# Down's product and the decoder's product spread over the four column tiles of TensorE; another order of the last steps

## The chip, the cores and the metric

The kernel runs on one core of a Trainium2 chip, and the metric is the device time of one execution in microseconds (us). The engines of the core run side by side: TensorE (PE; its loads of weights are shown as PEld), VectorE (DVE), ScalarE (ACT), GpSimd (POOL) and SyncE (SP, which here only starts DMAs). Each takes its instructions in the order of its own program, and they wait for one another on semaphores. All data are float32. TensorE writes its products into PSUM, of which this kernel uses eight banks of 128 partitions x 512 numbers: `ps_h`, `ps_f`, `ps_1`, `ps_k` and the four of `ps_g` (called `ps_s`, `ps_t`, `ps_a`, `ps_l`).

A product whose result has at most 32 rows needs only 32 of the array's 128 columns. Which 32 columns it takes follows from the PSUM partitions that it writes (0 to 31, 32 to 63, 64 to 95, 96 to 127). These are the four column tiles, and the profile shows such a product as 128*32.

## The reference

Four layers with residuals, for each of 32 samples `b` with its own `cond` vector of 128 numbers; `x` is 256 positions x 256 features:

```
# layer 0, adapter with 64 hidden units; dg, db, ug, ub = cond @ gamma or beta
down = relu(x @ (down_project * dg + db))
x = x + (down @ (up_project * ug + ub) + x)
# layer 1, modulated linear
x = x + clip(((x * style1) @ W1.T) * demod1 + bias, -256, 256)
# layer 2, attention among the 16 heads of one position, q = k = v = kx
kx = modulated_linear(x);  A = softmax(kx @ kx.T / 4);  x = x + modulated_linear(A @ kx)
# layer 3, decoder of rank K = 30
U = (cond @ W_dec + b_dec).reshape(257, 30);  param = U @ V
x = x + x @ param[:256] + param[256]
```

Layer 3 is computed as two products: r = x3 @ U[:256] + U[256] (30 numbers for each position), and r @ V.

## The kernel before, in words

Features lie on partitions, in two chunks of 128 (`C = 2`); a sample's 256 positions (`S`, tokens) are the moving columns. Samples are worked on in a skewed pipeline. Step `i` does layer 0 and `l1` of sample i+4, `key` of i+3, `scores` of i+1, attention's second product, its turning and the output projection of i, and layer 3 of i-2. TensorE's program of a steady step is: `down_and_l3_in(i+4, i-2)`, `scores(i+1)`, `up_and_l3_out(i+4, i-2)`, `attend(i)`, `key(i+3)`, `turn(i)`, `l1(i+4)`, `out_proj(i)`. Nothing schedules this: for every engine the order is written out by hand, `fill` for steps -4 to -1, `step` for 0 to 28, and a list of calls for what is left of samples 27 to 31.

The place of the change is `down_and_l3_in` (lines 364 to 390). Down's result has 64 rows (`HID`): two products per chunk (L382), in tiles 0 and 1. The decoder's first product has 30 rows: one product per chunk (L387), in tile 2 (`LOW`, partitions 64 to 93). All move 256 columns and write the bank `ps_h`; tile 3 has none of them. A float32 product is run as two passes, each with its own load of weights, so L382 stands for eight passes a step and L387 for four. Then `relu` (L693, ScalarE) makes `hid` of down's rows, `r` (L1109 on VectorE in the steps, L738 on ScalarE in the last ones) adds the bias to the decoder's rows and makes `rr`, and `up_and_l3_out` multiplies both on (L403 into `ps_f`, L411 into `ps_l`).

Other lines that are spoken of: `scores` L448 and `attend` L461 (32 products of 64 columns, all four tiles in turn), `key` L436, `turn` L470 (transposes of `on`, which VectorE's L1100 makes), `l1` L424, `out_proj` L493; ScalarE: `put_parameters` L650, `mask_probs` L708, `make_wo` L680 and L687; GpSimd: `make_x2` L842, `make_wk` L868, `probs` L854, `make_x3` L861. `l3_in(b)` and `l3_out(b)` are the two layer-3 products alone, in the last steps.

## Time and profile before

| | |
|---|---|
| median of 3 runs | 359.6 us (358.88 to 359.93) |
| the profiled execution | 359.43 us, of which span 357.6 us |
| PE busy | 343.8 us, 96% of the span |
| DVE, ACT, POOL busy | 287.2, 263.3, 256.3 us |
| granted clock of TensorE, mean | 0.998 of full speed |

The span is what lies between the first and the last instruction; 1.8 us of the execution lie outside it. Busy time counts an engine as busy while any of its instructions runs, so products that run side by side in different tiles count once. The times of matmuls in a timeline are the pass from entering the array to the modelled end of its result, longer than the gap to the next pass of the same tile.

### The profile page before, as it was taken

What the parts mean: (1) busy time and instruction counts of PE and PEld (TensorE: products, weight loads), DVE (VectorE), ACT (ScalarE), POOL (GpSimd) and SP (SyncE); (2) the same over time, 40 slices, a digit from 0 to 9 for tenths busy, and PEclk for the clock granted to TensorE, in tenths of its full rate; (3) what the DMA queues carried; (4) which work ended last, traced back from release to release, by engine and by line L of the source; (5) the groups of instructions that cost most, each with busy time, mean ns of one, the idle gap of its engine ahead of it and who ended that gap; (6) DMA issues with size and microseconds to landing.
All of it is one profiled execution on the core that took longest, in us unless ns stands there. A gap on an engine that the chain in (4) does not pass through costs nothing.

```text
span 357.6 us, 14862 instructions
## 1 busy us (share of the span) xinstructions
PE 343.8 (96%) x5714; PEld 268.9 (75%) x5714; DVE 287.2 (80%) x458; ACT 263.3 (74%) x566; POOL 256.3 (72%) x289
## 2 busy tenths in 40 slices
PE   3999989999999999999999999999999999997996
PEld 3565767778878888888888788888887888886663
DVE  0579888978888898888888888988888888887852
ACT  1834876877787787788777877877887778785861
POOL 6645598878777788777887877787778887852310
PEclk9999999999999999999999999999999999999999
DMA  7984456355666665646465666565555657334312
GB/s 215 338 310 134 156 188 188 115 157 194 201 187 183 195 185 164 204 134 219 163 183 187 189 198 192 172 207 179 163 163 159 206 172 209 111 99 125 117 53 88
DMA packets 45640, 62.60 MB, mean 175 GB/s; under 512 B 6892, under 2 KB 24042, under 8 KB 45578
## 3 DMA queue, kind: packets, MB, share of 16 engines
q1 hardware_dynamic: 40298, 50.23, 46.4%
q10 hardware_dynamic: 5280, 11.49, 8.6%
q8 instruction: 46, 0.75, 0.9%
q14 instruction: 16, 0.13, 0.1%
HBM read 36.41 MB, written 16.89 MB: 149 GB/s over the span
## 4 chain that ended last, share of the span: by engine, by line
PE 86%; DVE 5%; issue 3%; DMA 2%; POOL 2%; ACT 1%; SPq 0%; DVEq 0%; POOLq 0%
PE ps_k L436 16%; PE ps_k L493 15%; PE ps L424 14%; PE ps_g L461 9%; PE ps_g L448 8%; PE ps_f L403 8%; PE ps_h L382 7%; PE ps_g L470 4%; PE ps_g L411 2%; PE ps_h L387 1%; DMA bc<-rows_dram 1%; DMA cols<-columns 1%; DVE su L1100 1%; PE ps_h L303 1%; DVE ct L1062 1%
## 5 line engine op out<-in xcount | busy, mean ns | idle before, releaser
L854 POOL TENSOR_TENSOR su<-su,sinv 128x512 f32<-128x512 f32 x32 | 33.6, 1049 | 44.4 <-DVE sinv L1089 44.3
L436 PE MATMUL ps_k<-wk,x 128*128 128x256 f32 x256 | 63.7, 392 | 0.4 <-POOL x L842 0.3
L700 ACT ACTIVATE y<-ps,cols,pa 128x256 f32<-128x256 f32 x64 | 32.7, 561 | 39.7 <-PE ps L424 39.6
L424 PE MATMUL ps<-x,w 128*128 128x256 f32 x256 | 60.7, 380 | 0.0
L493 PE MATMUL ps_k<-su,wo 128*128 128x256 f32 x244 | 58.2, 380 | 0.1
L842 POOL TENSOR_TENSOR x<-x,yc 128x512 f32<-128x512 f32 x32 | 41.0, 1282 | 23.9 <-DVE yc L1048 23.9
L436 PEld LDWEIGHTS ps_k<-wk,x 128*128 128x128 f32 x256 | 46.0, 189 | 9.2 <-issue 1.5
L493 PEld LDWEIGHTS ps_k<-su,wo 128*128 128x128 f32 x244 | 46.0, 190 | 7.5 <-issue 0.9
L424 PEld LDWEIGHTS ps<-x,w 128*128 128x128 f32 x256 | 46.3, 190 | 6.1 <-issue 1.0
L448 PE MATMUL ps_g<-bk,km 128*32 128x64 f32 x2048 | 44.4, 220 | 0.4 <-issue 0.4
L708 ACT ACTIVATE am<-pt,pair 128x512 f32<-128x512 f32 x64 | 42.5, 715 | 1.3 <-DVE pt L1094 1.2
L641 ACT ACTIVATE km<-ct,odd 128x512 f32<-128x512 f32 x64 | 42.2, 707 | 0.0
L448 PEld LDWEIGHTS ps_g<-bk,km 128*32 128x32 f32 x2048 | 37.4, 109 | 5.5 <-issue 0.6
L461 PEld LDWEIGHTS ps_g<-bv,am 128*32 128x32 f32 x2048 | 30.3, 110 | 10.7 <-issue 10.6
L1100 DVE STREAM_TRANSPOSE su<-ps_g 128x512 f32<-128x512 f32 x32 | 34.2, 1068 | 4.3 <-PE ps_g L461 2.4
L411 PE MATMUL ps_g<-rr,vms 34*128 34x256 f32 x128 | 36.1, 402 | 0.6 <-ACT rr L738 0.6
L403 PE MATMUL ps_f<-hid,wu 64*128 64x256 f32 x128 | 35.9, 401 | 0.4 <-issue 0.3
L387 PE MATMUL ps_h<-x,pb 128*30 128x256 f32 x128 | 33.5, 384 | 2.3 <-issue 2.3
L461 PE MATMUL ps_g<-bv,am 128*32 128x64 f32 x2048 | 35.6, 221 | 0.1
L868 POOL TENSOR_TENSOR wk<-w3s,bc 128x512 f32<-128x512 f32 x28 | 35.6, 1273 | 0.0
L382 PE MATMUL ps_h<-xin,wd 128*32 128x256 f32 x256 | 33.9, 385 | 0.0
L861 POOL TENSOR_TENSOR x<-x,su 128x512 f32<-128x512 f32 x30 | 32.7, 1090 | 1.4 <-ACT su L729 1.4
(124 smaller groups left out, 694.8 us busy)
## 6 DMA issues: line engine op xcount, KB each, us to landing
bc<-rows_dram SPq DMA_DIRECT2D x30, 448.0 KB, 4.4
xin<-xT SPq DMA_DIRECT2D x32, 256.0 KB, 2.9
v_dram<-vt SPq DMA_DIRECT2D x32, 256.0 KB, 2.2
bv<-v_dram SPq DMA_DIRECT2D x128, 64.0 KB, 2.2
bk<-ct SPq DMA_DIRECT2D x126, 64.0 KB
outT<-su ACTq DMA_DIRECT2D x27, 256.0 KB, 3.5
su<-wdec ACTq DMA_DIRECT2D x7, 480.0 KB, 5.1
outT<-su SPq DMA_DIRECT2D x4, 256.0 KB, 3.2
```

The lines of the kernel that those rows point to most:

```text
L382: mm = pe.matmul(ps_h[32 * n:32 * n + 32, 0:S], wd[:, c, 32 * n:32 * n + 32], xin[:, par, c * S:(c + 1) * S], start=(c == 0), stop=(c == C ...
L403: mm = pe.matmul(ps_f[:, c * S:(c + 1) * S], wu[:, c * P:(c + 1) * P], hid[:, :], start=True, stop=True, skip_group_check=True)
L411: mm = pe.matmul((ps_t if last and c == 1 else ps_l)[:, c * S:(c + 1) * S], vms[LOWP, c * P:(c + 1) * P], rr[LOWP, :], start=True, stop=Tr ...
L424: mm = pe.matmul(ps_1[:, o * S:(o + 1) * S], w1[:, c, o * P:(o + 1) * P], x1[:, c * S:(c + 1) * S], start=(c == 0), stop=(c == C - 1), ski ...
L436: mm = pe.matmul(ps_k[:, a * D:(a + 1) * D], x2[:, slot, c * S + a * P:c * S + (a + 1) * P], wk[:, par, c, :], start=(c == 0), stop=(c == ...
L448: mm = pe.matmul(ps_s[32 * c:32 * c + 32, m * NQ * H:(m + 1) * NQ * H], km[:, 2 * H * g:2 * H * (g + 1)], bk[:, slot, :, H * g:H * g + H], ...
L461: mm = pe.matmul(ps_a[32 * q:32 * q + 32, m * NC * DH:(m + 1) * NC * DH], am[:, 2 * H * g:2 * H * (g + 1)], bv[:, slot, :, DH * v:DH * v + ...
L493: mm = pe.matmul(outs[o][:, o * S:(o + 1) * S], wo[:, par, c, o * P:(o + 1) * P], turned[:, c * S:(c + 1) * S], start=(c == 0), stop=(c == ...
L641: ins = act.activation(km[:, :].rearrange("p (u x h) -> p x u h", x=2, h=H)[:, x], ct[:, :].rearrange("p (u h) -> p u h", h=H), ACT.Copy, ...
L708: ins = act.activation(am[:, :].rearrange("p (u x h) -> p x u h", x=2, h=H)[:, x], pt[:, :].rearrange("p (u h) -> p u h", h=H), ACT.Copy, ...
L842: pool.tensor_tensor(x2[:, slot, :], x1[:, :], yc[:, :], ALU.add).then_inc(x2_ready, 1)
L1100: dve.transpose(on.rearrange("p (r h d) -> p d r h", r=2, h=H), ps_a.rearrange("p (m c d) -> p d c m", c=NC, d=DH)).then_inc(on_ready, 1)
```

## The change

1. Down and the decoder's first product are cut so that the four tiles have equally many columns. From sample 6 on, down's two products of a chunk move only tokens 0 to 191 in tiles 0 and 1 (`TOP`); the other 64 tokens are made in tiles 2 and 3 (`BOTTOM`, partitions 64 to 127). The decoder's product is cut into two times 128 tokens, in tile 2 (`LOW`) and tile 3 (`LAST_Q`), and writes `ps_f`, up's bank, as long as a down product is in the same step, else `ps_h`. Samples 0 to 4 have no decoder's product beside them: down is cut 128 to 128. Sample 5 stays whole.
2. `relu` and `r` therefore become two instructions each, and the decoder's last bias row (`PB_ULAST`) is kept on the partitions of `LAST_Q` too (one more small DMA and one more small product at the start).
3. Before the decoder's product TensorE also waits for `x1` of the sample before, since `ps_f` is read for it.
4. In a step ScalarE runs `relu` ahead of `put_parameters`. In step 0 TensorE runs `l1` ahead of `turn`, and the decoder's set-up ahead of the output projection.
5. In the last steps all four engines have a new order (TensorE's is shown in rows below; VectorE transposes the last values, `turn_values(31)`, after `softmax_shift(30)` instead of in step 28, and `turn_attended` of samples 29 and 30 ahead of more of the softmax work of the next one), and GpSimd instead of ScalarE multiplies the last three output weights (`make_wo`).

```diff
@@ -134,6 +134,9 @@
         LOW, LOWP = slice(HID, HID + K), slice(HID, HID + KP)
+        LAST_Q = slice(HID + 32, HID + 32 + K)
+        TOP, BOTTOM = slice(0, HID), slice(HID, P)
         ld_cond, ld_w3, ld_small = sem("ld_cond"), sem("ld_w3"), sem("ld_small")
         ld_gamma, ld_wdec = sem("ld_gamma"), [sem("ld_wdec0"), sem("ld_wdec1")]
...
@@ -203,6 +206,14 @@
         def has(b):
             return not isinstance(b, int) or 0 <= b < B
+        def split(b):
+            if isinstance(b, int) and b < 6:
+                return S if b == 5 else P
+            return S - HID
         def steps(eng, step):
@@ -215,6 +226,11 @@
             for i in range(LAST, B - 3):
                 step(i, i % UNROLL)
+        def l3_bank(b):
+            return ps_f if has(b + 6) else ps_h
         block = ctx.enter_context(nc.Block())
         @block.sync
...
@@ -353,13 +369,31 @@
                 mm.then_inc(dec_done, 1)
             def decoder_last():
-                pe.matmul(ps_h[LOW, 0:B], wds[:, D * K:(D + 1) * K], cond[:, :], start=True, stop=True,
-                          skip_group_check=True).then_inc(su_pe, 1)
+                for rows in (LOW, LAST_Q):
+                    mm = pe.matmul(ps_h[rows, 0:B], wds[:, D * K:(D + 1) * K], cond[:, :], start=True, stop=True,
+                                   skip_group_check=True)
+                mm.then_inc(su_pe, 1)
             def last_row(b):
                 return min(b, B - 1) if isinstance(b, int) else b
+            def down_part(b, par, c, rows, tokens):
+                for n in range(HID // 32):
+                    mm = pe.matmul(ps_h[rows.start + 32 * n:rows.start + 32 * n + 32, tokens], wd[:, c, 32 * n:32 * n + 32],
+                                   xin[:, par, c * S + tokens.start:c * S + tokens.stop],
+                                   start=(c == 0), stop=(c == C - 1), skip_group_check=True)
+                return mm
+            def l3_part(b3, slot, c):
+                for n, rows in enumerate((LOW, LAST_Q)):
+                    mm = pe.matmul(l3_bank(b3)[rows, 0:P], pb[:, slot, PB_U + c * K:PB_U + (c + 1) * K],
+                                   x3[:, slot, c * S + n * P:c * S + (n + 1) * P],
+                                   start=(c == 0), stop=(c == C - 1), skip_group_check=True)
+                if c == C - 1:
+                    mm.then_inc(r_done, 1)
             def down_and_l3_in(b, par, b3, slot):
                 if has(b):
@@ -374,20 +408,22 @@
                     else:
                         after(pe, x3_ready, b3)
                     after(pe, rr_ready, b3 - 1)
+                    if has(b):
+                        after(pe, x1_ready, b - 1)
+                at = split(b)
+                if has(b):
+                    down_part(b, par, 0, TOP, slice(0, at))
                 for c in range(C):
                     if last and c == 1:
                         after(pe, x3_ready, b3)
-                    if has(b):
-                        for n in range(HID // 32):
-                            mm = pe.matmul(ps_h[32 * n:32 * n + 32, 0:S], wd[:, c, 32 * n:32 * n + 32], xin[:, par, c * S:(c + 1) * S],
-                                           start=(c == 0), stop=(c == C - 1), skip_group_check=True)
-                        if c == C - 1:
-                            mm.then_inc(down_done, 1)
                     if has(b3):
-                        mm = pe.matmul(ps_h[LOW, 0:S], pb[:, slot, PB_U + c * K:PB_U + (c + 1) * K], x3[:, slot, c * S:(c + 1) * S],
-                                       start=(c == 0), stop=(c == C - 1), skip_group_check=True)
-                        if c == C - 1:
-                            mm.then_inc(r_done, 1)
+                        l3_part(b3, slot, c)
+                if has(b):
+                    mm = down_part(b, par, 1, TOP, slice(0, at))
+                    if at < S:
+                        for c in range(C):
+                            mm = down_part(b, par, c, BOTTOM, slice(at, S))
+                    mm.then_inc(down_done, 1)
             def up_and_l3_out(b, b3):
@@ -542,16 +578,17 @@
                     attend(i, j % 2)
                 if has(i + 3):
                     key(i + 3, (j + 3) % UNROLL, (j + 1) % 2)
+                if i == 0:
+                    l1(i + 4)
                 if has(i):
                     turn(i)
-                if has(i + 4):
+                if i == 0:
+                    decoder(1)
+                    decoder_last()
+                if has(i + 4) and i > 0:
                     l1(i + 4)
                 if i < B - 4:
                     out_proj(i, j % 2)
-                if i == 0:
-                    after(pe, on_ready, 0)
-                    decoder(1)
-                    decoder_last()
             for i in range(-4, 0):
                 fill(i, i % UNROLL)
...
@@ -674,10 +711,13 @@
                 act.wait_ge(su_dve, SU_LAST)
                 act.copy(pb[:, 0, PB_ULAST:], pb_all[:, 0, PB_ULAST:]).then_inc(pb_ready, 1)
-            def make_wo(b, par):
+            def put_output_parameters(b, par):
                 after(act, r_done, b - 2)
                 after(act, rr_ready, b - 2)
                 act.copy(pb[:, par, :], pb_all[:, bass.ds(b, 1), :].rearrange("p o n -> p (o n)")).then_inc(pb_ready, 1)
+            def make_wo(b, par):
+                put_output_parameters(b, par)
                 after(act, pb_ready, b)
                 after(act, o_done, b - 2)
                 scale_wo(par)
@@ -690,7 +730,11 @@
             def relu(b):
                 after(act, down_done, b)
                 after(act, up_done, b - 1)
-                act.activation(hid[:, :], ps_h[0:HID, 0:S], ACT.Relu).then_inc(hid_ready, 1)
+                at = split(b)
+                ins = act.activation(hid[:, 0:at], ps_h[TOP, 0:at], ACT.Relu)
+                if at < S:
+                    ins = act.activation(hid[:, at:S], ps_h[BOTTOM, at:S], ACT.Relu)
+                ins.then_inc(hid_ready, 1)
             def y(b):
                 after(act, l1_done, b)
...
@@ -769,8 +815,8 @@
                 if isinstance(i, int) and i == B:
                     z(i - 1, (j + 1) % 2)
                 if has(i + 4):
+                    relu(i + 4)
                     put_parameters(i + 4)
-                    relu(i + 4)
                 if isinstance(i, int) and i == 0:
                     mask_probs(0)
                 if has(i - 1) and not late:
@@ -808,21 +854,21 @@
             for a in range(2):
                 part = slice(64 + a, P, 2)
                 act.dma_start(bk[part, slot, 2 + a, :], ct[part, :]).then_inc(bk_in[slot], 16)
+            exp(B - 2)
             r(B - 5, (B - 5) % 2)
             mask_keys(B - 1)
-            exp(B - 2)
+            put_output_parameters(B - 3, (B - 3) % 2)
             z(B - 4, (B - 4) % 2)
-            make_wo(B - 3, (B - 3) % 2)
+            mask_probs(B - 2)
+            take_turned(B - 3)
             exp(B - 1)
-            take_turned(B - 3)
-            mask_probs(B - 2)
             r(B - 4, (B - 4) % 2)
+            put_output_parameters(B - 2, (B - 2) % 2)
             z(B - 3, (B - 3) % 2)
             mask_probs(B - 1)
-            make_wo(B - 2, (B - 2) % 2)
             take_turned(B - 2)
             r(B - 3, (B - 3) % 2)
-            make_wo(B - 1, (B - 1) % 2)
+            put_output_parameters(B - 1, (B - 1) % 2)
             take_turned(B - 1)
             r(B - 2, (B - 2) % 2)
             r(B - 1, (B - 1) % 2)
@@ -930,10 +976,20 @@
             pool.memset(bv[:, :, :, :], 0.0).then_inc(zero_v, 1)
             steps(pool, step)
+            def make_wo(b, par):
+                after(pool, pb_ready, b)
+                after(pool, o_done, b - 2)
+                pool.tensor_tensor(wo[:, par, :, :], wos[:, :, :], pb[:, par, PB_STYLEO:PB_STYLEO + C].unsqueeze(2).to_broadcast([P, C, D]),
+                                   ALU.mult).then_inc(wo_ready, 1)
             probs(B - 2)
+            make_wo(B - 3, (B - 3) % 2)
             make_x3(B - 4, (B - 4) % UNROLL, (B - 4) % 2)
             probs(B - 1)
+            make_wo(B - 2, (B - 2) % 2)
             make_x3(B - 3, (B - 3) % UNROLL, (B - 3) % 2)
+            make_wo(B - 1, (B - 1) % 2)
         @block.vector
         def _(dve):
...
@@ -1106,7 +1164,9 @@
                 after(dve, l3_done, b - 1)
                 if isinstance(b, int) and b == 0:
                     dve.wait_ge(zero_m, 3)
-                dve.tensor_scalar(rr[LOW, :], ps_h[LOW, 0:S], pb[LOW, par, PB_ULAST:PB_ULAST + 1], None, ALU.add).then_inc(rr_ready, 1)
+                for n, rows in enumerate((LOW, LAST_Q)):
+                    ins = dve.tensor_scalar(rr[LOW, n * P:(n + 1) * P], l3_bank(b)[rows, 0:P], pb[rows, par, PB_ULAST:PB_ULAST + 1], None, ALU.add)
+                ins.then_inc(rr_ready, 1)
             def make_out(b, par):
                 after(dve, l3_done, b)
```

TensorE, a steady step, before, from the end of one output projection:

```order
L493 MATMUL ps_k<-su,wo 128x256 x4
L382 MATMUL ps_h<-xin,wd 32x256 x2
L387 MATMUL ps_h<-x,pb 30x256
L382 MATMUL ps_h<-xin,wd 32x256 x2
L387 MATMUL ps_h<-x,pb 30x256
L448 MATMUL ps_g<-bk,km 32x64 x32
```

The same place in the change (L385 is down, L392 the decoder's product):

```order
L529 MATMUL ps_k<-su,wo 128x256 x4
L385 MATMUL ps_h<-xin,wd 32x192 x2
L392 MATMUL ps_f<-x,pb 30x128 x4
L385 MATMUL ps_h<-xin,wd 32x192 x2
L385 MATMUL ps_h<-xin,wd 32x64 x4
L484 MATMUL ps_g<-bk,km 32x64 x32
```

Six products have become twelve shorter ones; scores follow as before.

TensorE, the last steps, before, from the turning of sample 28 on (L470 turning, L387 decoder's first product, L448 scores, L493 output projection, L461 attention's second product, L411 decoder's second product):

```order
L470 MATMUL ps_g<-idn,su 128x128 x4
L387 MATMUL ps_h<-x,pb 30x256 x2
L448 MATMUL ps_g<-bk,km 32x64 x32
L493 MATMUL ps_k<-su,wo 128x256 x4
L461 MATMUL ps_g<-bv,am 32x64 x32
L448 MATMUL ps_g<-bk,km 32x64 x32
L411 MATMUL ps_g<-rr,vms 128x256 x2
L470 MATMUL ps_g<-idn,su 128x128 x4
L387 MATMUL ps_h<-x,pb 30x256 x2
L493 MATMUL ps_k<-su,wo 128x256 x4
L461 MATMUL ps_g<-bv,am 32x64 x32
```

The same place in the change (L506, L392, L484, L529, L497, L447 in the same sense):

```order
L506 MATMUL ps_g<-idn,su 128x128 x4
L484 MATMUL ps_g<-bk,km 32x64 x32
L529 MATMUL ps_k<-su,wo 128x256 x4
L392 MATMUL ps_h<-x,pb 30x128 x4
L497 MATMUL ps_g<-bv,am 32x64 x32
L447 MATMUL ps_g<-rr,vms 128x256 x2
L484 MATMUL ps_g<-bk,km 32x64 x32
L506 MATMUL ps_g<-idn,su 128x128 x4
L497 MATMUL ps_g<-bv,am 32x64 x32
L392 MATMUL ps_h<-x,pb 30x128 x4
L529 MATMUL ps_k<-su,wo 128x256 x4
```

The scores of sample 30 and the output projection of 28 now stand ahead of the decoder's product of sample 27, and the attention product of sample 30 ahead of that of 28.

GpSimd, the last instructions, before:

```order
L854 TENSOR_TENSOR su<-su,sinv 128x512
L861 TENSOR_TENSOR x<-x,su 128x512
L854 TENSOR_TENSOR su<-su,sinv 128x512
L861 TENSOR_TENSOR x<-x,su 128x512
L50 UNCONDITIONAL_BRANCH
```

In the change:

```order
L900 TENSOR_TENSOR su<-su,sinv 128x512
L983 TENSOR_TENSOR wo<-w3s,pb 128x512
L907 TENSOR_TENSOR x<-x,su 128x512
L900 TENSOR_TENSOR su<-su,sinv 128x512
L983 TENSOR_TENSOR wo<-w3s,pb 128x512
L907 TENSOR_TENSOR x<-x,su 128x512
L983 TENSOR_TENSOR wo<-w3s,pb 128x512
L50 UNCONDITIONAL_BRANCH
```

Three multiplications of output weights (L983) have come between `probs` and `make_x3`.

## Rows read from the trace of the kernel before

**Rows 1.** The page: busy time, share of the span, instructions of each engine.

```profile
PE 343.8 (96%) x5714; PEld 268.9 (75%) x5714; DVE 287.2 (80%) x458; ACT 263.3 (74%) x566; POOL 256.3 (72%) x289
```

**Rows 2.** The page: the chain that ended last, by engine.

```profile
PE 86%; DVE 5%; issue 3%; DMA 2%; POOL 2%; ACT 1%; SPq 0%; DVEq 0%; POOLq 0%
```

**Rows 3.** Three stretches: length, then busy time of each engine, clock, DMA.

```profile
20.00:64.00 44.00, 42.26 (x527) 30.56 (x526) 37.60 (x63) 28.35 (x63) 29.95 (x34) 1.00 0.56 182
94.50:310.50 216.00, 215.93 (x3874) 174.93 (x3873) 184.10 (x288) 173.49 (x376) 174.56 (x198) 1.00 0.59 181
310.50:357.60 47.10, 40.92 (x729) 29.93 (x728) 31.36 (x52) 28.46 (x59) 13.26 (x12) 0.98 0.30 97
```

**Rows 4.** Timeline of TensorE, a steady step: start, us, instruction.

```profile
153.46 0.41 PE L382 MATMUL ps_h<-xin,wd 128*32 128x256 f32 x2
153.47 0.40 PE L387 MATMUL ps_h<-x,pb 128*30 128x256 f32 x1
...
153.93 0.30 PE L448 MATMUL ps_g<-bk,km 128*32 128x64 f32 x2
154.13 0.39 PE L382 MATMUL ps_h<-xin,wd 128*32 128x256 f32 x2
...
154.34 1.07 PE L448 MATMUL ps_g<-bk,km 128*32 128x64 f32 x62
155.34 0.48 PE L403 MATMUL ps_f<-hid,wu 64*128 64x256 f32 x1
```

**Rows 5.** Timeline of TensorE, a step without a down product.

```profile
320.30 0.40 PE L387 MATMUL ps_h<-x,pb 128*30 128x256 f32 x1
320.31 0.31 PE L448 MATMUL ps_g<-bk,km 128*32 128x64 f32 x4
320.54 0.59 PE L387 MATMUL ps_h<-x,pb 128*30 128x256 f32 x2
320.76 0.31 PE L448 MATMUL ps_g<-bk,km 128*32 128x64 f32 x6
```

**Rows 6.** Timeline of the other engines beside rows 4 (in brackets: idle before).

```profile
153.34 0.38 DVE L1048 TENSOR_SCALAR yc<-y 128x512 f32<-128x512 f32 x1
...
153.80 1.28 POOL L842 TENSOR_TENSOR x<-x,yc 128x512 f32<-128x512 f32 x1 [0.41 <-DVE yc L1048]
...
153.97 0.19 ACT L650 COPY pa<-pa_all 128x6 f32 x1
...
154.56 0.38 ACT L693 ACTIVATE hid<-ps_h 64x256 f32<-64x256 f32 x1 [0.40 <-PE ps_h L382]
154.60 0.48 DVE L1109 TENSOR_SCALAR rr<-ps_h,pb 30x256 f32<-30x256 f32 x1 [0.89 <-PE ps_h L387]
154.84 1.00 ACT L729 ACTIVATE su<-ps_k,cols,pb 128x256 f32<-128x256 f32 x2
155.03 1.27 POOL L868 TENSOR_TENSOR wk<-w3s,bc 128x512 f32<-128x512 f32 x1
```

**Rows 7.** TensorE's waits from 10 to 64 us: total, times, longest.

```profile
PE ps_g L470 <- DVE su L1100: 0.9, 1, 0.9
```

**Rows 8.** Timeline of VectorE at the end of the start.

```profile
62.35 0.73 DVE L1094 STREAM_TRANSPOSE pt<-su 128x512 f32<-128x512 f32 x1 [0.85 <-POOL su L854]
...
65.36 0.48 DVE L1109 TENSOR_SCALAR rr<-ps_h,pb 30x256 f32<-30x256 f32 x1
```

**Rows 9.** Timeline of GpSimd, last steps.

```profile
327.42 1.09 POOL L861 TENSOR_TENSOR x<-x,su 128x512 f32<-128x512 f32 x1
```

**Rows 10.** Timeline of TensorE, last steps.

```profile
328.61 0.38 PE L387 MATMUL ps_h<-x,pb 128*30 128x256 f32 x1 [1.92 <-issue]
...
342.31 1.26 PE L461 MATMUL ps_g<-bv,am 128*32 128x64 f32 x64
...
348.10 1.05 PE L387 MATMUL ps_h<-x,pb 128*30 128x256 f32 x4
...
353.67 1.13 PE L411 MATMUL ps_g<-rr,vms 34*128 34x256 f32 x4 [0.56 <-ACT rr L738]
```

More of the change, by code:

```diff
@@ L1011, in decoder_last @@
                 dve.wait_ge(su_pe, SP_LAST)
[L1012 removed]
+                for rows in (LOW, LAST_Q):
+                    ins = dve.tensor_scalar(pb_all[rows, :, PB_ULAST], ps_h[rows, 0:B], bdl[rows, 0:1], None, ALU.add)
+                setup(ins)
                 assert count[0] == SU_LAST
```

27 lines of the change are left out of this document (15 added, 12 removed).

## The prediction

> **What bounds the kernel now.** I read the page's busy shares first, then the chain, then three stretches of time, and last the timelines of one step and of the end. TensorE is busy 96% of the span, the next engine 80% [rows 1], and 86% of the chain that ended last is TensorE's own work [rows 2]. The stretches tell where that holds [rows 3]. From 94.5 to 310.5 us TensorE is busy 215.93 of 216.00 us. These are 22 steps, so 216.0 / 22 = 9.82 us each, in which VectorE works 184.10 / 22 = 8.37 us and ScalarE and GpSimd about 7.9 us. There only less TensorE work makes the kernel faster. From 20 to 64 us TensorE looks nearly full too (42.26 of 44), but the others form a chain beside it (below). At the end TensorE is busy 40.92 of 47.10 us: 6.2 us of waiting that another order may win.
>
> **Down and the decoder's product, a steady step.** The block lasts from 153.46 to the scores' main group at 154.34, 0.88 us [rows 4]. In it tiles 0, 1 and 2 run four passes of 256 columns each, the three tiles side by side (L387 starts 0.01 us behind L382), while tile 3 is empty but for the first scores product at 153.93. The last passes start at 154.13 and the next group at 154.34, so one pass of 256 columns takes 0.215 us. The first takes 0.024 us longer (154.34 - 153.46 - 4 x 0.215, rounded). The change leaves tiles 0 and 1 four passes of 192 columns, 4 x 0.161 = 0.645 us. Tiles 2 and 3 get four passes of 128 for the decoder, 4 x 0.108 = 0.43 us, and four of 64 for down's rest. A pass of 64 has a price in the scores: 16 passes per tile from 154.34 to 155.34, changeover to the next shape included, thus at most 0.0625 us; in proportion to columns it would be 0.054. I take 0.056, as most of that changeover is at the end. Tiles 2 and 3 need 0.43 + 4 x 0.056 = 0.654 us. The block is then 0.024 + 0.654 = 0.68 us, a gain of 0.20 us a step. With 0.0625 it would be 0.18, and with no loss at all 0.88 - 0.75 x 0.86 - 0.024 = 0.21.
>
> Does the order of the twelve products allow this? The scores' passes of tiles 0 and 1 start at 320.31 [rows 5], beside a decoder's pass in tile 2 and ahead of its later passes, though they stand behind all of them in the program. So each tile works off its own queue. The six scores passes at 320.76, when the second decoder product has come to run, say how far: a tile holds the product that runs and one more, and only a third one for it blocks what is behind. In the new order (top, decoder, decoder, top, bottom, bottom) the decoder's second products wait behind the first ones, top's second ones behind their first at 0.32 us, and bottom's are taken in at 0.22 and 0.43 us, before tiles 2 and 3 are empty. No tile runs dry. The same rows show two banks, `ps_h` and `ps_g`, written at once, as `ps_f` and `ps_h` now are.
>
> The six products more would cost something if a product had a fixed price. The scores show none worth counting: 32 products in 1.0 us over four tiles are 0.125 us each, where 2 x 0.054 is their columns' share [rows 4]. The Trainium skill, "TensorEngine Tiling (Array Packing)", section Performance Considerations, speaks against this change: each matmul has some 60 cycles of overhead, and one should not take the tiling factor from a dimension that is already small. As an estimate from that page, 25 ns added to each of the four extra passes of tiles 2 and 3 is 0.10 us a step, and the block would gain 0.10 instead of 0.20. The measured 0.0625 us per pass leaves at most 9 ns for it.
>
> Blocks with 192 columns are those of samples 6 to 31, 26 of them. The first still stands behind the start's chain, so 25 x 0.20 = **5.0 us**.
>
> **Who must keep up.** `relu` becomes two instructions. ScalarE starts it 0.05 us after down's last pass is done, it takes 0.38 us, and the next instruction starts 0.28 us after it [rows 6]; `up` starts at 155.34. Two parts of 192 and 64 columns take about 0.23 + 0.22 = 0.45 us where 0.38 stood. The hidden rows are there at 155.01 in old times and `up` comes at 155.34, so 0.33 of slack remain. `r` becomes two of 128 columns: about 0.6 us for 0.48. But the decoder's product is now ready 0.4 us earlier in the block, and VectorE has idled 0.89 us before it [rows 6], so `rr` comes earlier than now. VectorE's work per step rises to about 8.5 us against a step of 9.6. Putting `relu` ahead of `put_parameters` moves the copy of `pa` from 0.51 us after the block's start to about 1.25, ready at 1.45. GpSimd's multiplication that needs it starts at 155.03, 1.57 after the block's start, as it follows `make_x2` (153.80 + 1.28). That is covered, by 0.1 us only; were it late, GpSimd's own idle 0.41 us a step takes it up first. ScalarE's `z` starts as late as before. The added wait for `x1` costs nothing: `l1` of that sample has already waited for it on the same engine. So nothing comes between, and 0.20 a step stays.
>
> **The start.** Down of samples 0 to 4 is halved (four passes of 128 columns instead of 256, 0.43 us less each), and `l1` now fills the 0.9 us in which `turn` waited [rows 7]. Together that is up to 3.0 us of TensorE. But VectorE waits 0.85 us for GpSimd at 62.35 and then works without a pause up to `rr` at 65.36 [rows 8], which the first joint `up` waits for. That chain comes from the first samples' set-up, the decoder's transposes and its biases on GpSimd, not from down. I count 0.25 us, from `x1` and `rr` a little earlier. The bounds are -0.2 (longer `relu` and `r`) and 3.0; I stay near the chain, since it has no down product in it.
>
> **The end.** TensorE waits 1.92 us at 328.61 for `x3` of sample 27, which GpSimd makes at 327.42 to 328.51 [rows 9, 10]. Now the scores of 30 and the projection of 28 come first and cover that. I followed the new order by hand with the durations of the old instructions: attention of 30 at 335.8 (it stood at 339.4), projection of 29 at 337.3 (337.5), attention of 31 at 341.6 instead of 342.31 [rows 10], since ScalarE makes `z` and the probabilities' mask for it right before. From there each decoder's product on the path is halved: four passes of 256 columns were 0.98 us from 348.10 to the next, now about 0.5. The last decoder's product comes at 350.1 instead of 352.06, the last `r` is 0.15 us longer, and the last L411 at 351.4 instead of 353.67: **2.3 us**. GpSimd's three multiplications of output weights have no row here; the nearest is L868, same shape and kind, 1.27 us [rows 6]. They delay `x3` of 28 and 29 to about 335.9 and 341.5, just ahead of their use. Bounds: the shorter products alone, 3 x 0.45 - 4 x 0.15 = 0.8, and 3.5 if TensorE waited nowhere.
>
> **Sum.** 0.25 + 5.0 + 2.3 = 7.55 us. From the profiled execution 359.43 - 7.55 = 351.9; the median of the runs shown is 0.17 higher, and from it I forecast 352.1 us.
>
> **Rivals.** *Half the block's gain*: short passes or loads of weights cost more than in the scores. 0.10 a step, 25 x 0.10 + 2.55 = 5.05, time 354.6. For it: 64 columns is the shortest pass here; against it, they run at full rate [rows 4]. Chance 0.10. *The end gives only the shorter products*: a new wait (`x3` behind the output weights on GpSimd) replaces each old one. 359.6 - 5.25 - 0.8 = 353.6, chance 0.10. *TensorE's time goes to another wait in each step*: the two-part `relu` comes after the scores. Then the steps stay at 9.8 and only start and end gain, 357.1. It would need 0.33 us more than I found. Chance 0.05. *It doesn't do what it says*, and within 0.3% (1.1 us, about what a measurement of this kernel can tell from no change) nothing is seen: 0.03. *Slower*: the passes start in the order of the program, across tiles. Then a product's second pass holds up the next tile's first; the list of lengths 0.161, 0.108 and 0.056 walked in order ends at 1.36 us, with the 0.024 the block is 1.38, 0.50 a step more. 359.6 + 12.5 - 2.55 = 369.6. It turns slower once the block lasts over 0.88 + 2.55 / 25 = 0.98 us. Against it: passes overtake [rows 5], and under that rule three tiles couldn't start within 0.01 us [rows 4]. Chance 0.04. The Trainium skill states such a rule in "TensorE: Matmul & The Clock Gate", section The mechanism: matmuls start and end strictly in program order. The trace here disagrees, with scores at 320.31 ahead of a decoder's pass at 320.54.
>
> The forecast itself has 0.68, with a range of its own of 350.8 to 353.4 (0.18 to 0.21 a step, end 1.5 to 3.0). For 8 in 10 I take 350.2 to 354.7. Faster 0.93, same 0.03, slower 0.04.
>
> **What would show it.** In the new profile: steady steps of 9.62 us; 0.68 us from the first L385 to the scores' main group; TensorE still busy in all of 94 to 306 us; no idle before L439; `rr` ended before the scores end; the start of sample 6's `up` at about 65.9; the last L447 at 353.67 - 7.55 = 346.1. Wrong would be waits of TensorE on `hid` or `rr` in each step, a block of over 0.75 us, or idle time in the end above 3 us.

## The result, and the profile after

| | before | after |
|---|---|---|
| median, us (lowest to highest) | 359.27 (358.27 to 361.7), 19 runs | 357.47 (356.15 to 359.58), 19 runs |
| ratio, 95% interval | | 0.995 (0.9937 to 0.9962) |
| the profiled execution, us | 359.43 | 356.87 |

The change makes the kernel 0.5% faster, where 2.1% were forecast and the range began at 1.4%. Each step of the sum can be read off the profiled executions:

| stretch | before, us | after, us | gain | forecast |
|---|---|---|---|---|
| start of the span to sample 6's block (down and scores) | 64.21 | 66.10 | -1.89 | 0.25 |
| sample 6's block to sample 31's, 25 steps | 246.29 | 243.80 | 2.49 | 5.0 |
| sample 31's block to the end of the span | 47.12 | 44.81 | 2.31 | 2.3 |

The end came as forecast, the steps gave half, and the start lost. The page of the changed kernel (its row on busy time, and the chain by engine):

```profile
PE 338.2 (95%) x6092; PEld 274.7 (77%) x6092; DVE 293.7 (83%) x486; ACT 267.1 (75%) x596; POOL 260.5 (73%) x292
...
PE 79%; POOL 6%; issue 6%; DMA 3%; DVE 2%; ACT 1%; ACTq 0%; SPq 0%; POOLq 0%; DVEq 0%
```

TensorE's busy time fell from 343.8 to 338.2 us [rows 1], and the chain shows 6% "issue" for 3% before [rows 2]: time in which TensorE waits for nothing that the profile shows. Four stretches of the changed kernel (length, busy time of PE, PEld, DVE, ACT and POOL, clock, DMA share, GB/s):

```profile
20.00:66.10 46.10, 43.27 (x563) 31.72 (x561) 38.25 (x64) 29.01 (x68) 30.70 (x36) 0.96 0.55 180
95.88:240.12 144.24, 144.24 (x2821) 121.56 (x2821) 128.73 (x211) 120.79 (x271) 119.70 (x135) 1.00 0.60 186
240.12:309.90 69.78, 68.23 (x1318) 57.05 (x1317) 60.26 (x99) 56.62 (x128) 55.87 (x63) 1.00 0.56 176
309.90:354.70 44.80, 38.55 (x765) 30.13 (x764) 32.34 (x54) 27.17 (x59) 16.45 (x15) 0.96 0.32 102
```

In the second row TensorE is never idle, and its 15 steps take 144.24 / 15 = 9.62 us, undisturbed ones 9.60. In the third it is idle 1.55 us, and in the first the mean clock is 0.96, which was 1.00 [rows 3]. The block of a steady step in TensorE's timeline:

```profile
240.12 0.36 PE L385 MATMUL ps_h<-xin,wd 128*32 128x192 f32 x2
240.13 0.41 PE L392 MATMUL ps_f<-x,pb 128*30 128x128 f32 x4
...
240.59 0.39 PE L385 MATMUL ps_h<-xin,wd 128*32 128x64 f32 x10
240.79 1.08 PE L484 MATMUL ps_g<-bk,km 128*32 128x64 f32 x64
```

240.12 to 240.79 is 0.67 us, as worked out from [rows 4]. And this is one of the places where the steps' gain went, again TensorE's timeline, three steps later:

```profile
270.64 1.08 PE L484 MATMUL ps_g<-bk,km 128*32 128x64 f32 x64
273.17 0.45 PE L439 MATMUL ps_f<-hid,wu 64*128 64x256 f32 x1 [1.44 <-issue]
```

`hid` was finished at 271.48 and `rr` at 271.38, and `up` starts at 273.17. Nothing that it needs is late. From sample 6 to 31 the stretch is 243.80 - 25 x 9.603 = 3.7 us longer than undisturbed steps would be, almost all of it by such idle times (some 0.2 us is sample 6's `up`, which waits for `rr`). Before this excess was 246.29 - 25 x 9.802 = 1.2 us.

**What the idle times have in common.** TensorE's instructions come by a DMA queue of their own. The page's rows on it, of before and of after:

```profile
q8 instruction: 46, 0.75, 0.9%
```

```profile
q8 instruction: 49, 0.80, 0.9%
```

These are packets of 16 KB. TensorE's stream has 11,867 instructions before and 12,623 after (two for each of a float32 product's two passes, and the waits that stand as instructions), and 256 x 46 = 11,776, 256 x 49 = 12,544: a packet is 256 instructions. The Trainium skill, "Advanced Engine Details and Errata", section ISA Cache, says that a cache line holds 16 KB or 256 instructions; that agrees. In the steady steps almost every unexplained gap lies at the 193rd to 200th instruction, counted from the trace's first and modulo 256 (the remainder of a division by 256), and work goes on 2.15 to 3.0 us after a packet of this queue has started. So I took it that an end of a packet costs time where it falls in a dense stretch: scores and attention issue 195 instructions in 2.4 us, while the widest products take 7 us for as many. A steady step had 366 instructions and has 390. Where no row is shown, the length of a gap is given from the start of one pass to the start of the next, some 0.2 us more than the idle time of a row (1.66 us for the 1.44 above).

### The profile page after: what moved, and what is told of

Same layout as the page of the kernel before. It is cut to its first block, busy times and chain, and to the rows that moved or that the text cites. A ratio compares the mean times of both kernels' runs of the same rounds, so it can differ in the third digit from the quotient of the medians.

```text
span 354.7 us, 15677 instructions
## 1 busy us (share of the span) xinstructions
PE 338.2 (95%) x6092; PEld 274.7 (77%) x6092; DVE 293.7 (83%) x486; ACT 267.1 (75%) x596; POOL 260.5 (73%) x292
## 4 chain that ended last, share of the span: by engine, by line
PE 79%; POOL 6%; issue 6%; DMA 3%; DVE 2%; ACT 1%; ACTq 0%; SPq 0%; POOLq 0%; DVEq 0%
PE ps_k L472 15%; PE ps_k L529 14%; PE ps L460 13%; PE ps_g L497 9%; PE ps_f L439 8%; PE ps_g L484 7%; PE ps_h L385 5%; PE ps_g L506 4%; PE ps_g L447 2%; DMA bc<-rows_dram 1%; DMA rows_dram<-su 1%; POOL pb_all L894 1%; DMA cols<-columns 1%; PE ps_f L392 1%; POOL su L900 1%
## 5 line engine op out<-in xcount | busy, mean ns | idle before, releaser
L472 PE MATMUL ps_k<-wk,x 128*128 128x256 f32 x256 | 65.1, 398 | 0.3 <-issue 0.3
L529 PE MATMUL ps_k<-su,wo 128*128 128x256 f32 x244 | 58.3, 380 | 0.0
L472 PEld LDWEIGHTS ps_k<-wk,x 128*128 128x128 f32 x256 | 47.0, 193 | 9.7 <-issue 1.7
L529 PEld LDWEIGHTS ps_k<-su,wo 128*128 128x128 f32 x244 | 45.9, 190 | 6.9 <-issue 0.4
L497 PEld LDWEIGHTS ps_g<-bv,am 128*32 128x32 f32 x2048 | 30.7, 110 | 12.4 <-issue 12.4
L447 PE MATMUL ps_g<-rr,vms 34*128 34x256 f32 x128 | 36.8, 407 | 1.9 <-ACT rr L783 1.9
L497 PE MATMUL ps_g<-bv,am 128*32 128x64 f32 x2048 | 36.0, 221 | 2.0 <-issue 1.9
L484 PE MATMUL ps_g<-bk,km 128*32 128x64 f32 x2048 | 35.7, 219 | 0.7 <-issue 0.4
L484 PEld LDWEIGHTS ps_g<-bk,km 128*32 128x32 f32 x2048 | 34.3, 110 | 1.5 <-issue 0.8
L1127 DVE STREAM_TRANSPOSE vt<-kx 128x512 f32<-128x512 f32 x32 | 32.9, 1029 | 0.0
L1120 DVE STREAM_TRANSPOSE ct<-kx 128x512 f32<-128x512 f32 x32 | 32.5, 1017 | 0.1
```

What stands on the lines that cost most here:

```text
L447: mm = pe.matmul((ps_t if last and c == 1 else ps_l)[:, c * S:(c + 1) * S], vms[LOWP, c * P:(c + 1) * P], rr[LOWP, :], start=True, stop=Tr ...
L472: mm = pe.matmul(ps_k[:, a * D:(a + 1) * D], x2[:, slot, c * S + a * P:c * S + (a + 1) * P], wk[:, par, c, :], start=(c == 0), stop=(c == ...
L484: mm = pe.matmul(ps_s[32 * c:32 * c + 32, m * NQ * H:(m + 1) * NQ * H], km[:, 2 * H * g:2 * H * (g + 1)], bk[:, slot, :, H * g:H * g + H], ...
L497: mm = pe.matmul(ps_a[32 * q:32 * q + 32, m * NC * DH:(m + 1) * NC * DH], am[:, 2 * H * g:2 * H * (g + 1)], bv[:, slot, :, DH * v:DH * v + ...
L529: mm = pe.matmul(outs[o][:, o * S:(o + 1) * S], wo[:, par, c, o * P:(o + 1) * P], turned[:, c * S:(c + 1) * S], start=(c == 0), stop=(c == ...
```

## The experiments

Beside each median stands that of the kernel before on the same chip. The last columns are from the profiled execution: when sample 6's block starts, from there to sample 31's, and from there to the end.

| kernel | median, us | before | ratio (95%) | block 6 | 6 to 31 | end |
|---|---|---|---|---|---|---|
| before | 359.27 | | | 64.21 | 246.29 | 47.12 |
| after | 357.47 | 359.27 | 0.995 (0.9937 to 0.9962) | 66.10 | 243.80 | 44.81 |
| e1 after again | 356.07 | 359.3 | 0.9911 (0.988 to 0.9943) | 66.59 | 241.89 | 45.49 |
| e2 early down whole | 355.08 | 359.3 | 0.9885 (0.9867 to 0.9902) | 64.72 | 243.66 | 46.27 |
| e3 four tiles alone | 357.98 | 359.3 | 0.9956 (0.9929 to 0.9984) | 65.82 | 242.63 | 48.66 |
| e4 new end alone | 358.85 | 359.3 | 0.9994 (0.9978 to 1.001) | 64.89 | 245.35 | 46.43 |
| e5 before, products cut | 362.96 | 359.54 | 1.0116 (1.0089 to 1.0142) | 64.65 | 247.83 | 47.77 |
| e8 steps of 384 | 352.2 | 359.54 | 0.9802 (0.9784 to 0.9821) | 64.49 | 240.45 | 44.61 |
| e9 the same, shifted by 60 | 356.85 | 359.54 | 0.9918 (0.9905 to 0.9931) | 69.31 | 240.79 | 44.60 |
| e10 as e2, shifted by 48 | 356.81 | 359.54 | 0.9923 (0.9897 to 0.9949) | 65.33 | 243.12 | 45.18 |
| e11 as e8, shifted by 76 | 367.04 | 359.51 | 1.0242 (1.0177 to 1.0307) | 69.56 | 248.98 | 46.40 |
| e12 after, shifted by 48 | 359.38 | 359.51 | 0.9978 (0.9951 to 1.0004) | 65.75 | 244.23 | 45.48 |
| e13 before, fewer waits | 360.15 | 359.24 | 1.0035 (1.0012 to 1.0057) | 65.35 | 245.51 | 49.32 |
| e15 after, 384, shifted by 48 | 356.35 | 359.51 | 0.9912 (0.9878 to 0.9946) | 67.48 | 240.41 | 44.97 |

**e1, the change again.**

> The change itself once more, unaltered, for a second profile. Theory F (TensorE's instructions come late): in the steady steps TensorE again stands still inside or right behind the scores or attention products for 0.2 to 1.5 us at a few places, each about 195 instructions behind a multiple of 256 counted in TensorE's instructions and less than 2.3 us after a 16 KB packet on the instruction queue; 1 to 4 us in all. Theory C (the start): granted clock at half again for some 3 us near 23 us, first joint block at about 66.1 us. Rival (luck of one execution): both gone, first joint block near 64.5, steps 9.60 us without a break. Median 357.4 us in any case.

The lost start repeats, half clock at the same place, and so do gaps in the steps: 241.89 us, 1.8 above 25 undisturbed steps. Which steps have them differs, but a gap of 1.1 us at 270.60 us is at the same instruction as after's largest.

**e2, early down whole.**

```diff
             if isinstance(b, int) and b < 6:
-                return S if b == 5 else P
+                return S
```

> Down of samples 0 to 4 not cut to 128 and 128 tokens but whole in tiles 0 and 1 as before; all else as in the change. Theory C: the halved products leave TensorE idle before it multiplies sample 1's up, and the granted clock falls to half for 3.4 us; whole, no drop, key of sample 0 back near 23.4 us, first joint block at 64.2 to 64.8, and the median 1.3 to 1.9 us under the change: about 355.8. Rival (what makes the start late is the order of step 0, or the cut of the decoder's set-up): the same as the change, 357.4, first joint block at 66.

No half clock near 23 us, and sample 6's block 1.4 to 1.9 us earlier than in the two runs of the change. So the halved products of samples 0 to 4 cost the start. The medians point the same way in all three pairs that differ by these products, whole against halved: 355.08 and 356.07 us here (the intervals of the ratios overlap); 356.81 and 359.38 in e10, of two executions only, and e12; 352.2 and 356.35 in e8 and e15, though e15 also has 48 semaphore instructions more at its start. The steps kept 3.6 us of gaps, at other steps than in e1: the stream is 80 instructions shorter there.

**e3 and e4, the change in two parts**: the four tiles from sample 6 on, with step 0 and the last steps as before; and the new last steps, with down and the decoder's product as before.

> Only the four even tiles from sample 6 on (and the two-part relu and r with them, relu ahead of the copy); early samples whole, step 0 and the last steps in the order of before. Gain of 26 blocks x 0.20 = 5.2 us plus 1.3 us for the shorter decoder products of the end if nothing is in the way: 352.8. Theory F: stalls of 1 to 3 us more than before take back some: 354 to 356. Rival (a wait on relu or r in each step): steps of over 9.7 us, 357 to 358.

> The kernel before with the new order of the last steps alone on all engines, output weights by GpSimd, decoder's products of 256 columns as before. By my hand count the order alone is worth 2.3 less 1.3 for the shorter products, 1.0 us: 358.3. Rival (the order is worth nothing, all of the end's gain is the shorter products): 359.3.

e3 has undisturbed steps of 9.60 us and 2.6 us of gaps; with them it takes most of its steps' gain. It loses 1.5 us in the end, but in this execution the granted clock is half there from 336.37 to 339.79 us: the output projection takes 3.25 us for 2.0 and the attention product behind it 1.43 for 1.10, some 1.6 us in all. Without that, as an estimate from these rows, its end would be 0.1 us shorter than before. e4 has clean steps of 9.80 us and an end 0.7 us shorter. Neither alone came near its share of the end's 2.3 us, so it seems that the new order and the halved decoder's products need each other; with one profile each, and that half clock in e3's, this is not shown.

**e5, more instructions without the fourth tile.** The kernel before, each of these products cut into two of 128 columns in its own tile (the decoder's is shown; down's likewise). (This kernel no longer makes the right sums: its two halves are started and accumulated in turn in the same rows of one bank. Where the sums are lost was not looked into; the instructions and columns are as said.)

```diff
-  mm = pe.matmul(ps_h[LOW, 0:S], pb[...], x3[:, slot, c * S:(c + 1) * S], start=(c == 0), ...)
+  for h in range(2):
+      mm = pe.matmul(ps_h[LOW, h * P:(h + 1) * P], pb[...], x3[:, slot, c * S + h * P:c * S + (h + 1) * P], start=(c == 0), ...)
```

> The kernel before, its columns of down and of the decoder's product cut in two halves of 128 in the same three tiles: the same columns in all, 24 instructions a step more on TensorE (390 for 366), nothing else changed. Theory A (TensorE's instructions come in packets of 256, and where the stretch of scores and attention runs through 195 of them in 2.4 us the next packet is late): steps stay at 9.80 us, but some five to nine of the 25 are 0.1 to 1.7 us longer, each by one gap at the 193rd to 200th instruction mod 256, together 1 to 4 us; about 361.5 us. Theory B (the cut itself costs, a price for each product): every block longer, all steps 9.85 to 10.1, 361 to 367 us, no gaps at such places. Theory C (the gaps of the changed kernel belong to its fourth tile or its new order): nothing here, 359.3.

The undisturbed step is 9.85 us for 9.80: four more passes in each tile cost 0.05 us, 0.012 each. Above these steps lie 247.83 - 25 x 9.85 = 1.6 us of gaps, the largest at the 193rd and 194th instruction mod 256 (0.33 us at 196.93, of which 0.15 above that pass's usual, and 0.52 at 205.10). So the gaps need no fourth tile and no new order. But they are few: 1.6 us above undisturbed steps where before has 1.2, below the five to nine late steps of theory A. Both theories were right in part. In the profiled execution the steps are 1.5 us longer, 1.2 by the price and 0.3 by gaps; the start and the end are 0.4 and 0.7 us longer, and what made those is not shown.

**e8 and e9, steps of one and a half packets.** The kernel of e2, but TensorE leaves out a wait that an earlier one of its own has met already, and the one for the last output, which VectorE's order gives. That takes 6 semaphore instructions out of a step: 384 instead of 390, and the ends of the packets stay on three places of the step.

```diff
+            value = (b + 1) * per if per > 1 else b + 1
+            if eng is nc.tensor:
+                if met.get(id(s), 0) >= value:
+                    return
+                met[id(s)] = value
+            eng.wait_ge(s, value)
...
-                    after(pe, xo_ready, b3 - 1)
+                    if not has(b3 + 6):
+                        after(pe, xo_ready, b3 - 1)
```

> The changed kernel with the early samples' down whole, and TensorE without the waits that an earlier wait of its own has met already (and without the one on the last output, which VectorE's order gives): 6 semaphore instructions a step fewer, so 384 = one and a half packets of 256, and the packets' ends fall on the same three places of a step all along, one of them in the middle of scores and attention in every second step. Theory A (late instruction packets): a gap of 0.2 to 0.6 us in nearly every second step, at the 193rd to 196th instruction mod 256, some 12 of them, 3 to 7 us together over the 25 steps; about 355 to 359 us. Theory B (the gaps come from something else, such as the loads): as in the kernel with 390, a few gaps at scattered steps, 353 to 355 us.

> The same kernel with 15 products of 128x32 more (60 instructions) on TensorE before sample 3's down, into a bank that is written again at once, so that every packet's end in the steady steps lies 60 instructions earlier and none falls in the middle of scores and attention. Theory A: hardly a gap in 25 steps (under 1 us together, 240.0 to 241.5 us from the block of sample 6 to that of sample 31), 3 to 6 us faster than the kernel without the 15 products, about 352 us and faster than both kernels. Theory B: the 15 products only cost, 0 to 1 us slower than without them.

I had the places wrong. e8 has no gap in its steps and is the fastest kernel of the study, 2.0% under before. That a packet's end lies in a dense stretch is not enough: in e8 a packet's 256 begin at the 67th instruction of every second step, and mostly the next packet is asked for 0.25 to 0.9 us before TensorE comes to that place. I then sorted the packets of all runs by the place in the step where their 256 begin. Of 55 times that the next one was late by over 0.15 us in kernels with 384 or 390 a step, 49 lie at places 111 to 141, where it is asked for up to 1.0 us after TensorE has passed the place, or at 359 to 385, where it is up to 2.7 us. e8 has 67, 195 and 323. With the 366 of before, whose packets begin all over the step, one packet in 25 steps was late; and e9, which has 135 among its places, has one late packet. So the place alone does not decide. What sets the time of asking (how far the queue ahead of the engine has run, the load on the DMA engines) I don't know.

e9's steps are nearly clean as well (240.79), but its 15 products cost the start 4.8 us. TensorE's timeline there:

```profile
35.34 3.79 PE L548 MATMUL ps_f<-idn 128*128 128x32 f32 x30
39.06 1.50 PE L392 MATMUL ps_h<-xin,wd 128*32 128x256 f32 x6
```

These passes of 32 columns load 128 columns of weights each. At full clock they start 112 ns apart, the last ones 214 ns, as the granted clock is half from 38.24 to 41.65 us: 3.79 us in all, and half clock for the next products too. The Trainium skill, "TensorE: Matmul & The Clock Gate", section LDWEIGHTS (loading the stationary operand), gives columns / 1.2 in ns, 107 for 128; the measured 112 is near it.

**e11, e8's instructions, the packets elsewhere.** 76 semaphore instructions at TensorE's start, nothing else (two waits of the program become one instruction, so 152 are written, and 96 for the 48 of e10, e12 and e15).

```diff
+            for _ in range(152):
+                pe.wait_ge(zero_m, 1)
             pe.wait_ge(ld_cond, 16 * 3)
```

> The kernel with steps of 384 instructions, which had no gap in 25 steps and ran in 352.2 us, with 76 semaphore instructions more at TensorE's start, before its first load lands. The steady steps are the same instruction for instruction; only the ends of the packets move, to the two places of a step where all the gaps of the other kernels lay: a packet's first instruction at about the 115th to 120th of a step, and at about the 370th to 375th. Theory A (late instruction packets): a gap of 0.1 to 0.6 us in one step and of 0.2 to 1.5 us in the next, 5 to 14 us together from the block of sample 6 to that of sample 31 (245 to 254 us in place of 240.5), the kernel at 357 to 367 us. Theory B (the gaps come from loads, from the order or from the fourth tile, and the 6 semaphore instructions fewer had cured them): 240.5 us again, 352 to 353.5 us.

Two steps of e8, and the same two of e11 (the columns of the stretches above):

```profile
218.49:237.70 19.21, 19.21 (x378) 16.18 (x377) 17.17 (x29) 16.11 (x38) 15.95 (x18) 1.00 0.60 189
```

```profile
219.29:239.03 19.74, 19.18 (x371) 15.81 (x359) 16.93 (x28) 15.62 (x37) 15.74 (x18) 1.00 0.59 181
```

In these two steps TensorE's busy time is the same, and e11 has half a microsecond without work more. The attention of the first of them in e11's timeline:

```profile
221.53 1.08 PE L507 MATMUL ps_g<-bv,am 128*32 128x64 f32 x59
223.18 0.31 PE L507 MATMUL ps_g<-bv,am 128*32 128x64 f32 x5 [0.56 <-issue]
```

TensorE's waits (total, times, longest) in e11 from 69 to 319 us:

```profile
PE ps_g L507 <- issue: 3.0, 8, 0.6
PE ps_g L457 <- issue: 0.3, 2, 0.2
```

and all that there are in e8 from 64 to 305:

```profile
PE ps_f L447 <- DVE rr L1176: 0.2, 1, 0.2
```

The gap is in the middle of one group, in which no product waits for another engine. The whole stretch from sample 6 to 31, e8 and then e11:

```profile
64.49:304.94 240.45, 240.29 (x4702) 202.46 (x4701) 215.44 (x352) 201.28 (x452) 199.84 (x226) 1.00 0.59 184
69.56:318.54 248.98, 245.40 (x4701) 203.74 (x4700) 215.78 (x352) 202.02 (x452) 199.73 (x226) 1.00 0.58 178
```

The same instructions, 8.5 us apart. 3.6 us of it are idle time; the rest counts as busy, since the modelled end of a pass covers a short standstill behind it. With the starts of the passes of both laid side by side, all of the 8.5 us lies at the 184th to 207th instruction modulo 256, and none elsewhere in the steps. Where the packets end makes the difference. In these 25 steps 10 packets that begin at place 119 and 10 that begin at place 375 had a late successor. Theory A had 5 to 14 us. Another 5.1 us of the difference lie at the start, where 76 semaphore instructions hold the first down product back from 12.99 to 16.53 us, and 1.8 in the end, where the clock is half from 341.98 to 345.39 us.

**e10, e12 and e15, the start.**

> The changed kernel with the early samples' down whole, and 48 semaphore instructions more at TensorE's very start, where it waits for the first loads anyway: the 194th instruction of the stream is then reached near 21.4 us, as in the changed kernel, and not near 26. Theory A (the loss at the start is a late instruction packet, behind which the clock falls): an idle time near 21.4 to 22.7 us at that instruction, perhaps half clock from 23.4 us on, and sample 6's block at 65.5 to 66.6 us; in the steady steps the gaps lie at other steps than without the 48. Theory B (the halved early products lose the time): no idle time there, full clock, sample 6's block at 64.7 us as with whole products.

> The changed kernel, halved early products and all, with 48 semaphore instructions more at TensorE's start, before its first load lands; nothing else. Theory A (the idle time before sample 1's up is a late instruction packet, and the clock falls after it): no idle time near 22 us, as the instruction 194 of the stream then comes before 20 us and its packet was asked for early; no half clock at 23.4 us; the block of sample 6 at 64.7 to 65.5 us; about 1 to 1.5 us faster than the changed kernel. Theory B (the halved products themselves make up wait): idle from 22.0 to 22.7 us again, half clock behind it, sample 6's block at 66.1 to 67 us, no faster. In the steady steps 1 to 4 us of gaps by either.

> The change whole, halved early products too, with TensorE's waits that an earlier one had met dropped (steps of 384) and the 48 semaphore instructions at TensorE's start, so that the packets' ends lie at the same places of a step as in the kernel that ran in 352.2 us. Theory A: no gap in the steady steps (240.2 to 240.8 us from sample 6's block to sample 31's), no idle time near 22 us, 352 to 353.5 us, which is what the change is worth without late packets. Theory B: a start as in the changed kernel (sample 6's block at 66.1 to 67 us) and 353.5 to 355 us.

In after, the idle time at 22 us happens to lie at instruction 193 too, so I took it for a late packet. That theory fell: e10 passes this instruction at 22.3 us without a pause, and e12 and e15 have theirs although their packets end elsewhere. The cause is in ScalarE's timeline of after, and of e2:

```profile
21.11 1.02 ACT L744 ACTIVATE y<-ps,cols,pa 128x256 f32<-128x256 f32 x2
22.02 0.26 ACT L734 ACTIVATE hid<-ps_h 64x128 f32<-64x128 f32 x1
22.29 0.27 ACT L736 ACTIVATE hid<-ps_h 64x128 f32<-64x128 f32 x1
```

```profile
20.91 1.02 ACT L744 ACTIVATE y<-ps,cols,pa 128x256 f32<-128x256 f32 x2
21.83 0.37 ACT L734 ACTIVATE hid<-ps_h 64x256 f32<-64x256 f32 x1
```

ScalarE does `y` of sample 0 first. `hid` of sample 1 comes then, 0.54 us in two parts where it was 0.37, and TensorE, done 0.5 us earlier than in e2 with the halved down, waits for it. TensorE's timeline in after:

```profile
20.32 0.66 PE L385 MATMUL ps_h<-xin,wd 128*32 128x128 f32 x16
20.91 1.08 PE L355 MATMUL ps_g<-su,x 128*128 128x32 f32 x8
22.67 1.34 PE L439 MATMUL ps_f<-hid,wu 64*128 64x256 f32 x4 [0.68 <-issue]
24.07 3.31 PE L472 MATMUL ps_k<-wk,x 128*128 128x256 f32 x8
```

in e2:

```profile
21.37 1.08 PE L355 MATMUL ps_g<-su,x 128*128 128x32 f32 x8
22.38 1.13 PE L439 MATMUL ps_f<-hid,wu 64*128 64x256 f32 x4
23.88 1.97 PE L472 MATMUL ps_k<-wk,x 128*128 128x256 f32 x8 [0.37 <-POOL x L888]
```

and in before:

```profile
21.95 1.13 PE L403 MATMUL ps_f<-hid,wu 64*128 64x256 f32 x4
23.37 1.96 PE L436 MATMUL ps_k<-wk,x 128*128 128x256 f32 x8 [0.29 <-POOL x L842]
```

Behind the wait the granted clock falls to half of full speed, the lower of its two levels, from 23.39 to 26.80 us, and the key product takes 3.31 us for 1.96. e12's profiled execution keeps full clock, with a wait of 0.47 us at this place and one of 0.31 before the key product. Its block 6 is at 65.75, 0.4 us after e10's; e15's, with 0.71 us of wait and half clock from 24.77 to 28.18, is 2.1 us after. So against their likes with whole products the profiles with the fall lose 1.4 to 2.1 us, and the one without it 0.4. The 0.4 is not clear of the spread: among the profiles with whole early products and full clock block 6 stands anywhere from 64.21 to 65.82 (e3, where TensorE waits 0.58 us for `wd` at 27.99 and 1.12 for `su` at 50.11). The clock fell in the three profiles where TensorE was idle 0.68 to 0.71 us here (after, e1, e15) and not where it was 0.47 (e12) or 0.37 (e2); whether this length decides is not shown. e15 has clean steps (240.41 us), as expected, but with its start it doesn't beat e8.

**e13, are the fewer waits themselves the gain?**

> The kernel before, TensorE without the waits that an earlier wait of its own has met already: 361 instructions a step for 366, nothing else. Theory A (a packet's end costs where it falls, the waits themselves nothing): undisturbed steps stay 9.80 us; the packets' ends now fall all over the step instead of on a few places, some 3 to 6 of them where the next packet is late, 0.5 to 3 us together; 358.5 to 361.5 us. Theory B (the waits dropped are themselves what made the kernel of 352.2 us faster than its like with 390 instructions): 2 to 4 us faster than before, 355 to 357.5 us.

No. Undisturbed steps stay 9.80 us, and the kernel is 0.35% slower. There I was wrong in where: the steps have 0.4 us of gaps and no late packet of note (three to six were expected). In the profiled execution, 1.8 us above its kernel's median, the loss is at the start (1.1 us) and the end (2.2 us), where the clock is half from 337.96 to 341.37 us.

## Why the prediction was wrong

- *The block, 0.68 us in place of 0.88*: right, 0.67. The four tiles work from queues of their own, products of 64 columns run at their columns' rate, and the slower rival fell. A cut does have a price, 0.012 us a pass in e5; the 0.67 us hold it. The scores' passes of 64 columns start 0.056 us apart in each tile, as the prediction took it.
- *Who must keep up*: right in the steps. `rr` in two parts takes 0.72 us (0.6 said) and `hid` 0.55; `up` waits for neither. That check I made for the steady step only.
- *"So nothing comes between, and 0.20 a step stays"*: this step failed. Undisturbed steps fell by 0.20 us (9.80 to 9.60), worth 5.0. But the prediction asked which engine, buffer or wait could come between, and not TensorE's own supply of instructions. With 390 a step, packets of instructions came late where they had hardly done so with 366, and that took back 3.7 - 1.2 = 2.5 us. That late packets are the cause, e8, e11 and e15 show: with the packets' ends elsewhere the same steps are clean, 240.41 us in e15. How much they cost differs from one execution to the next: the same kernel took 243.80 us for these steps in after and 241.89 in e1. Why 366 a step had only one late packet is open. The sign was to be had from the trace of before, inside one group of scores, at the 193rd instruction:

```profile
75.12 1.07 PE L448 MATMUL ps_g<-bk,km 128*32 128x64 f32 x60
76.59 0.30 PE L448 MATMUL ps_g<-bk,km 128*32 128x64 f32 x2 [0.40 <-issue]
```

- *"It has no down product in it"*: this failed too. The start was taken for a chain on VectorE and GpSimd only, with 0.25 us gained and -0.2 as the bound. Halved early products make ScalarE's part longer and TensorE idle at 22 us; with the clock's fall behind it 1.9 us are lost, of them perhaps 0.4 by the wait alone (e12 against e10). My bound had the longer `relu`, not the clock. `l1` did fill the wait of `turn`, and nothing came of it, as said.
- *The end, 2.3 us*: right, 2.31, the exact agreement by luck. On TensorE it repeats where the clock holds: the last L447 starts 40.6 to 40.7 us after sample 31's block in after, e2, e8, e9 and e15, and 41.25 in e10, where the last L411 stood at 43.2; in e1 and e12, with half clock for 3.4 us before it, 41.55. (e2's longer end in the table lies behind its last product: 5.6 us follow it, 3.9 to 4.3 in the others.) In after, sample 31's block stands 0.6 us earlier than before; with that added the attention of 30 is at 335.4 (335.8 was followed), that of 31 at 341.2 (341.6), the last decoder's product at 349.65 (350.1) and the last L447 at 351.1 (351.4). Two new waits are there (1.05 us for `rr` at 330.96, 0.76 before the attention of 30), and the last L447 runs in half clock, 1.56 us for 1.13.
- In all: -1.89 + 2.49 + 2.31 = 2.91 us less span, of which 0.35 went outside of it again (2.16 us for 1.81): 359.43 to 356.87.

With whole early products and steps of 384, e8 has what I forecast for the change: 352.2 us, where the forecast was 352.1. Its steps give 246.29 - 240.45 = 5.8 us and its end 2.5, its start takes 0.3. The agreement is in part luck: the 5.8 hold 0.9 us that before lost to its own idle times and that the forecast didn't count, and the start has the other sign.

## What to carry to other kernels

Before cutting products into more and shorter ones, count the engine's instructions per step against its packets of 256, and look in the trace for gaps inside one group that wait for nothing: their index modulo 256 tells if a packet was late. The cure can be a few needless waits less, so that the packets' ends stay on harmless places; e8 against e11 shows that the places decide over 8.5 us of 350. Which places are harmless was found by trying, and my own forecast of them failed. And a shortened stage off the bound is not free: here it made TensorE idle beside ScalarE, and in three of four profiles the clock fell behind it.

## What the hardware showed that I had not expected

- TensorE's instructions arrive in packets of 16 KB, 256 instructions, and work goes on 2.15 to 3.0 us after a late one has started. The longest gap was 1.66 us from one pass to the next (at 271.51 in after), 1.5 above the usual.
- A pass of 32 columns behind 128 columns of weights costs 112 ns at full clock (e9); one of 64 columns behind 32 columns of weights costs 56 ns in its tile (the scores in after).
- Semaphore instructions are not free on an engine with nothing else to do: the 76 at e11's start come 0.106 us apart and held the first down product back by 3.5 us, though TensorE would have waited 5.3 us for its first load anyway. In a busy step 6 fewer changed nothing: undisturbed steps are 9.60 us with 390 instructions and with 384.
